# Expert routing in batches inside the causal attention stage, and contiguous block loads in the expert stage

## Chip, core and metric

The kernel runs on one core of one Trainium2 chip. The metric is the device time of one execution in microseconds (us); of several runs the median is quoted. The engines are TensorE (PE, with its weight loads listed apart as PEld), VectorE (DVE), ScalarE (ACT), GpSimd (POOL) and SyncE (SP), which here only issues transfers. Each engine works through its own instruction list in order and waits on semaphores.

## The reference

One layer over 32 x 256 x 512 inputs: dilated attention, causal windowed attention with a residual, and a mixture of 8 experts with a residual. After dilation 4096 tokens of 512 values are left.

```python
h = _L0_tok_ref(x, Wqkv, b_qkv, Wout, b_out)                  # every second segment of 128, 16 heads
h = h + _L0_attn_ref(_layernorm(h), Wq, bq, Wkv, bkv, Wo, bo)  # window 128, 16 meta keys, RoPE
h = h + _L0_ffn_ref(_layernorm(h), router_w, w1, w2, w3)
...
logits = xf @ router_w.T                                  # [4096, 8]
topk_vals, topk_idx = jax.lax.top_k(logits, 2)
topk_weights = jax.nn.softmax(topk_vals, axis=-1)
gate = jax.nn.silu(jnp.einsum('nd,edf->enf', xf, w1))
value = jnp.einsum('nd,edf->enf', xf, w2)
expert_out = jnp.einsum('enf,efd->end', gate * value, w3)
out = jnp.sum(expert_out[topk_idx, tok] * topk_weights[..., None], axis=1)
```

## The kernel before

Three stages follow one another, each in its own block; at the end of a block all engines meet at a barrier. Each engine's order is written out by hand in the block, with software pipelining by `iteration` functions.

**Dilated attention** works on 16 pairs of tiles. On the side POOL splits the experts' first-layer weights into a high and a low half and stores them to `halves_dram`.

**Causal attention** works on 32 tiles of 128 tokens. In iteration i, PE projects tile i, transposes and multiplies the probabilities of tile i-1, projects the output of tile i-2 and computes router logits of tile i-3. DVE takes q and k (`take_q`, `take_k`), the reciprocals of the softmax sums, the norm of the next tile, the router's partial sums (`take_parts`), the rotation (`rope`, L764), the residual sum `b_h` (L791), the scaling of y, the row maxima, and the norm of tile i-2. POOL computes two reciprocal roots (`rstd`, L593), the sine half of the rotation (`rotate`, L599), spreads reciprocals (L606) and moves v (L614). ACT does the exponentials and evictions. SP stores h2 and the normed tile (`xn_dram`) and loads the next h1 and residual. PE's transposes of the rotated q (L888) wait for `rope`, those of k (L892) also for `b_h`, since they share a PSUM bank. Most iterations run in a loop; the last three are written out.

**Experts.** First comes routing over all 4096 tokens at once. DVE finds the two largest logits and their one-hot marks. PE counts, by 33 matmuls with a triangle and with ones, how many tokens of an expert come before each token. DVE turns the counts into slots; slots of an expert form blocks of 128, 71 blocks in all (`NBLOCK`). To get lists of tokens by block, DVE compares rows and blocks (`in_blk` L1273, `in_row` L1275), ACT and POOL mark them, and PE multiplies 64 pairs. Then DVE derives index lists. POOL gathers a block's 128 rows of `xn_dram` by an indirect DMA (`gather`, L1186), four blocks ahead. A block is transposed (L1365), split, multiplied by both halves (L1380) and by w3 (L1395), weighted (`d_y`, L1320), and added to the output rows by an indirect DMA with add (`scatter`, L1203). Expert halves are loaded by POOL (L1161), 16 transfers of 1 MB: ten (`EARLY`) before the lists are made, six after the first four gathers.

## Time and profile before

| | us |
|---|---|
| median of 3 runs (1416.7 to 1418.06) | 1417.1 |
| the profiled execution, its time | 1419.46 |
| its span in the trace | 1417.9 |
| first transposed block of the expert stage (L1365) | 1035.15 |
| steady causal iteration, from 28 starts of L683, 559.7 to 944.5 | 14.25 |
| steady expert block, step of the chain of waits | 5.17 |

PE is busy 94% of the span, DVE 57%, ACT 55%, POOL 43%. Start times are us from the start of the span. A row of the timeline has the start, the duration, engine, line, operation, output and inputs, and in brackets how long the engine idled before and on whom. Shares over the whole span mix three stages that have different limits, so each stretch is read by itself.

### The profile page before, as it was taken

To read this page: it belongs to the slowest core of one execution; us is meant where nothing else is said; L and a number is where in the kernel's file an instruction comes from. 1 tells how busy PE (TensorE), PEld (TensorE's weight loads), DVE (VectorE), ACT (ScalarE), POOL (GpSimd) and SP (SyncE) were. 2 spreads that over 40 slices of the span, in tenths; PEclk is the share of its full clock that TensorE was granted. 3 is DMA by queue.
4 is the path that set the end of the run, shared out by engine and by line. 5 is a ranking of instruction groups with operands and counts; after the bars stand their busy time and mean duration, and the time that the engine had idled before them with its cause. 6 is when DMAs were issued, how large, how long until landed. Compare 5 with 4: busy or idle time off the path is not lost. (4 is left out here: it accounts for less than half of the span.)

```text
span 1417.9 us, 33012 instructions
## 1 busy us (share of the span) xinstructions
PE 1326.6 (94%) x10587; PEld 1053.1 (74%) x10588; DVE 804.3 (57%) x1572; ACT 780.2 (55%) x3012; POOL 606.8 (43%) x733
## 2 busy tenths in 40 slices
PE   6999999999999769999999999995369999999997
PEld 5998889888898647777778777774246666666665
DVE  5645554455545548787877777873733334444333
ACT  6766676766767337777777777773122222222221
POOL 2555645444543222323232323231645555555554
PEclk9999999999999879999999999996579999999999
DMA  7144424332342141222222221221986555565565
GB/s 273 56 139 133 133 96 136 101 111 89 111 133 81 60 172 61 79 69 74 74 71 77 68 78 68 75 68 65 297 230 107 102 103 98 102 104 102 98 104 82
DMA packets 73310, 151.78 MB, mean 107 GB/s; under 512 B 13568, under 2 KB 15232, under 8 KB 72896
## 3 DMA queue, kind: packets, MB, share of 16 engines
q0 software_dynamic: 32032, 79.26, 24.2%
q1 hardware_dynamic: 41248, 72.14, 15.8%
q8 instruction: 17, 0.28, 0.1%
q14 instruction: 13, 0.11, 0.0%
HBM read 81.87 MB, written 69.50 MB: 107 GB/s over the span
## 5 line engine op out<-in xcount | busy, mean ns | idle before, releaser
L668 ACT ACTIVATE b_probs<-b_bank,b_neg_max 128x128 f32<-128x128 f32 x512 | 182.5, 405 | 31.5 <-DVE b_neg_max L773 31.5
L253 ACT ACTIVATE a_probs<-a_bank,a_neg_max 128x64 f32<-128x64 f32 x512 | 153.2, 412 | 77.5 <-DVE a_neg_max L335 77.5
L1380 PE MATMUL d_bank<-halves,d_xg_T_hi 128*128 x568 | 186.3, 409 | 2.3 <-DVE d_xg_T_lo L1304 2.3
L593 POOL TENSOR_TENSOR b_rstd<-b_var,b_minus_half 128x1 f32<-128x1 f32 x64 | 35.2, 550 | 335.4 <-DVE b_var L732 332.7
L387 PE MATMUL a_bank<-a_x_hi,wqkv_hi 128*128 128x256 f32 x512 | 146.6, 286 | 12.9 <-DVE wqkv_lo L294 10.4
L387 PE MATMUL a_bank<-a_x_lo,wqkv_hi 128*128 128x256 f32 x512 | 146.4, 286 | 0.0
L387 PE MATMUL a_bank<-a_x_hi,wqkv_lo 128*128 128x256 f32 x512 | 146.2, 286 | 0.0
L253 ACT ACTIVATION_READ_ACCUMULATOR a_probs<-a_bank,a_neg_max 128x1 f32 x512 | 139.2, 305 | 0.0
L246 ACT ACTIVATE a_k_blk<-a_bank,a_bqk_sb 32x256 f32<-32x256 f32 x256 | 119.5, 467 | 33.3 <-PE a_bank L387 30.1
L1308 DVE TENSOR_TENSOR d_hidden<-d_gate,d_bank 128x256 f32<-128x256 f32 x71 | 29.9, 421 | 185.2 <-ACT d_gate L1133 185.2
L1395 PE MATMUL d_bank<-weights_arena,d_hidden_T 128*128 x284 | 133.7, 593 | 0.5 <-ACT d_hidden_T L1137 0.5
L1203 POOL DMA_INDIRECT out<-d_y,d_idx_out x71 | 113.3, 1596 | 41.3 <-issue 17.2
L668 ACT ACTIVATION_READ_ACCUMULATOR b_probs<-b_bank,b_neg_max 128x1 f32 x512 | 124.7, 243 | 0.0
L1133 ACT ACTIVATE d_gate<-d_bank 128x256 f32<-128x256 f32 x71 | 27.3, 384 | 175.9 <-PE d_bank L1380 175.9
L300 DVE COPY a_probs_T<-a_bank 128x512 f32<-128x512 f32 x64 | 41.4, 686 | 143.3 <-PE a_bank L410 143.3
L1380 PEld LDWEIGHTS d_bank<-halves,d_xg_T_hi 128*128 128x128 f32 x568 | 102.5, 190 | 22.5 <-issue 2.9
L1380 PE MATMUL d_bank<-halves,d_xg_T_lo 128*128 x284 | 112.6, 397 | 0.0
L387 PEld LDWEIGHTS a_bank<-a_x_hi,wqkv_hi 128*128 128x128 f32 x512 | 98.5, 192 | 13.3 <-issue 12.8
L387 PEld LDWEIGHTS a_bank<-a_x_lo,wqkv_hi 128*128 128x128 f32 x512 | 98.6, 193 | 0.6
L387 PEld LDWEIGHTS a_bank<-a_x_hi,wqkv_lo 128*128 128x128 f32 x512 | 98.6, 193 | 0.0
L1186 POOL DMA_INDIRECT d_xg<-xn_dram,d_idx_in x71 | 71.9, 1013 | 60.2 <-POOL d_idx_in L1183 32.8
L175 POOL TENSOR_TENSOR a_h1b<-h_out,small_bo 128x512 f32<-128x512 f32 x32 | 49.4, 1542 | 105.5 <-DVE h_out L343 105.5
(205 smaller groups left out, 3475.1 us busy)
## 6 DMA issues: line engine op xcount, KB each, us to landing
halves<-halves_dram POOLq DMA_DIRECT2D x16, 1024.0 KB, 14.0
a_x_raw<-x_pairs SPq DMA_DIRECT2D x16, 512.0 KB, 4.2
weights_arena<-w POOLq DMA_DIRECT2D x32, 256.0 KB, 3.3
h_dram<-h_out SPq DMA_DIRECT2D x32, 256.0 KB, 2.0
h1b_dram<-a_h1b SPq DMA_DIRECT2D x32, 256.0 KB, 4.2
halves_dram<-chunk_hi POOLq DMA_DIRECT2D x32, 256.0 KB, 2.3
halves_dram<-chunk_lo POOLq DMA_DIRECT2D x32, 256.0 KB, 2.9
next_h<-h_dram SPq DMA_DIRECT2D x32, 256.0 KB, 2.8
```

The source lines that it names most:

```text
L175: pool.tensor_tensor(h1b[a][:], h1[a][:], bo_sb[:], ALU.add).then_inc(h1b_done, 1)
L246: last = nc.scalar.activation(k_blk[r, :, ft, h % 2, :], src.rearrange("p (s k) -> p s k", s=4), ACT.Identity, bias=bqk_sb[r, 4 + ft:5 + ft])
L253: last = nc.scalar.activation(probs[a][:, h, :], bank[2 * a + i][:, (h % 8) * SEG:(h % 8 + 1) * SEG], ACT.Exp, bias=neg_max[a][:, h:h + 1] ...
L300: nc.vector.tensor_copy(probs_T[:, 4 * i:4 * i + 4, :].rearrange("p h q -> p (h q)"), bank[4 + i][:]).then_inc(pT_taken, 1)
L387: last = nc.tensor.matmul(dst, w[:, kt, e:e + P], x[:, kt, :], start=n == 0, stop=n == 3 * KT - 1)
L593: pool.tensor_tensor(out[:], var[:], minus_half[:], ALU.pow).then_inc(done, 1)
L668: last = nc.scalar.activation(probs[:, g, j, :], bank[g][:, j * P:(j + 1) * P], ACT.Exp, bias=neg_max[:, h:h + 1], accum_out=sums[:, h:h + 1])
L1186: pool.indirect_dma_start(xg[slot][:], None, xn_dram, bass.IndirectOffsetOnAxis(idx_in[slot][:, 0:1], 0)).then_inc(xg_in[slot], 16)
L1203: pool.indirect_dma_start(out_dram, bass.IndirectOffsetOnAxis(idx_out[slot][:, 0:1], 0), y[par][:], None, compute_op=ALU.add).then_inc(add ...
L1308: V.tensor_tensor(hidden[par][:], gate[par][:], bank[2 + par][:, PAIR:2 * PAIR], ALU.mult).then_inc(hidden_done, 1)
L1380: last = nc.tensor.matmul(bank[2 + par][:], x[:, kt], w, start=n == 0, stop=n == 3 * KT - 1)
L1395: last = nc.tensor.matmul(bank[6 + par][:], hidden_T[:, ft], w3[:, bass.ds(e * EXP3 + ft * D, D)], start=ft == 0, stop=ft == 1)
```

## The change

Routing moves into the causal stage, in nine batches: tiles 0 to 2, then six times four tiles, then 27 to 29 and 30 to 31. For each batch c:

- DVE picks the two experts (`choose`, two visits of 6 and 7 small instructions) in iterations 4c+6 and 4c+7, between the rotation's cosine half and the reciprocals;
- PE counts (`rank`, up to 5 matmuls, ahead of iteration 4c+8) into bank 6, DVE takes the counts in iteration 4c+8 (`take_ranks` ahead of `take_q`, `pick_slots` later), weights and integer slots in iteration 4c+9;
- POOL makes a token number and a weight for each expert (`expert_weights`, four instructions);
- SP loads the tile's normed rows back (`load_rows`), and POOL writes them, with token and weights, to the rows of both their experts in a new DRAM array `xs_dram` (`scatter_rows`: two small copies and two indirect DMAs without add). It does so at the end of each iteration, ten iterations behind.

An expert owns a fixed region of `CAP` rows in `xs_dram`, so a slot is known without the totals; a row is 521 values. The output projection gets a wait on `q_taken`, which protects bank 6. SP writes pad rows from DRAM to DRAM in iteration 2 (eight transfers), SP and ACT write the tails of the experts' regions at the end. Batches 7 and 8 (tiles 27 to 29, 30 and 31) finish after the causal block. In the expert stage `in_blk`, `in_row`, the lists and the gathers are gone: SP reads a block's 128 rows by one plain transfer at an offset that DVE computes. POOL issues five halves in iterations 2 to 6, three at the end of the causal block, and eight after the last scattered tile. SP loads block 4 and later only after all halves have landed.

The order of DVE in a causal iteration before, from the cosine half of the rotation to the residual sum; `b_qk` holds q and k, `b_rot` the rotated ones:

```order
L759 TENSOR_TENSOR b_rope_c<-b_qk,small_cos 128x640 [waits b_k_taken]
L768 RECIPROCAL b_recip<-b_sums 128x16 [waits b_exp_done]
L736 TENSOR_SCALAR b_xn<-next_h,b_mv,b_rstd 128x512 [waits b_rstd1_done]
L804 COPY b_parts<-b_bank 128x128 [waits b_parts_full]
L764 TENSOR_TENSOR b_rot<-b_rope_c,b_rope_s 128x640 [waits b_sin_done,b_cos_done]
L791 TENSOR_TENSOR b_h<-b_bank,b_resid 128x512 [waits b_h2_stored,b_resid_in,b_wo_full]
```

And now, in an iteration that holds the second visit of `choose`:

```order
L998 TENSOR_TENSOR b_rope_c<-b_qk,small_cos 128x640 [waits b_k_taken]
L533 TENSOR_REDUCE r_top<-r_rest 128x4
L535 TENSOR_TENSOR r_hit<-r_rest,r_top 128x32 [waits r_picked]
L537 TENSOR_TENSOR r_hit_m<-r_hit,small_expert_m 128x32 [waits r_picked]
L539 TENSOR_REDUCE r_choice<-r_hit_m 128x4 [waits r_picked]
L541 TENSOR_TENSOR r_onehot<-small_expert_m,r_choice 128x4x8 [waits r_picked]
L550 TENSOR_TENSOR r_gap<-r_top 128x4 [waits r_ranked,r_exp_gap_done,r_picked]
L551 TENSOR_TENSOR r_chosen<-r_onehot 128x32
L1007 RECIPROCAL b_recip<-b_sums 128x16 [waits b_exp_done]
L975 TENSOR_SCALAR b_xn<-next_h,b_mv,b_rstd 128x512 [waits b_rstd1_done]
L1043 COPY b_parts<-b_bank 128x128 [waits b_parts_full]
L1003 TENSOR_TENSOR b_rot<-b_rope_c,b_rope_s 128x640 [waits b_sin_done,b_cos_done]
L1030 TENSOR_TENSOR b_h<-b_bank,b_resid 128x512 [waits b_h2_stored,b_resid_in,b_wo_full]
```

Seven instructions of a chain through the semaphore `r_picked` stand between the cosine half and the reciprocals, so ahead of the rotation `b_rot` and the sum `b_h`. The first visit has six, and a later iteration has three (weights, slots) behind the norm.

The order of POOL at the end of the causal block before, from the last v move to the first load of halves after the barrier:

```order
L614 COPY b_v<-b_v_next 128x128 [waits b_v_taken,b_pv_full]
L606 COPY b_recip_d<-b_recip 128x4x4x32 [waits b_recip_done]
L593 TENSOR_TENSOR b_rstd<-b_var,b_minus_half 128x1 [waits b_var2_done] x2
L484 UNCONDITIONAL_BRANCH
L1157 UNCONDITIONAL_BRANCH [waits barrier_Pool_Activation_PE_DVE_SP_gather]
L1164 MEMSET d_zero 128x512
L1165 MEMSET c_ones 128x128
L1166 MEMSET c_chosen 128x8
L1167 CAST c_before<-small_before 128x128
L1161 DMA halves<-halves_dram 128x4x512 x10
```

And now, from the last tile but two of batch 6 to the first tile behind the barrier; `r_idx` and `r_xrow` are a tile's slots and rows:

```order
L630 COPY r_idx<-r_slot_u 128x2 [waits r_scattered1,r_slots_done,r_weighed]
L631 COPY r_xrow<-r_meta 128x9
L636 DMA xs_dram<-r_xrow,r_idx 34688x521 [waits r_row_steps,r_xrow_in1]
L636 DMA xs_dram<-r_xrow,r_idx 34688x521
L786 TENSOR_TENSOR b_rstd<-b_var,b_minus_half 128x1 [waits b_var2_done]
L630 COPY r_idx<-r_slot_u 128x2 [waits r_scattered2,r_slots_done,r_weighed]
L631 COPY r_xrow<-r_meta 128x9
L636 DMA xs_dram<-r_xrow,r_idx 34688x521 [waits r_row_steps,r_xrow_in2]
L636 DMA xs_dram<-r_xrow,r_idx 34688x521
L649 DMA halves<-halves_dram 128x4x512 [waits b_kv_full]
L649 DMA halves<-halves_dram 128x4x512 x2
```

Between the last two reciprocal roots stand three tiles' scatters, the first of them shown in the same form as the one that stands here, and behind the second root one more tile and three loads of halves; behind the barrier five more tiles follow in the same way, in front of the last eight loads.

The diff, cut to its core:

```diff
-XROW = D + 2
+XROW = D + 1 + NE
+CAP = T + P
-EARLY = (0, 1, 2, 3, 7)
...
+def choose(nc, dve, r, logits, m8, c, k):
...
+    V.tensor_reduce(r["top"][k][:, js], src, AX.X, ALU.max).then_inc(r["picked"], 1)
+    dve.wait_ge(r["picked"], at + 1)
+    V.tensor_tensor(r["hit"][:, js], src, over_e(r["top"][k]), ALU.is_ge).then_inc(r["picked"], 1)
...
+    V.tensor_tensor(r["onehot"][:, js, k], over_j(m8), over_e(r["choice"]), ALU.is_equal).then_inc(r["picked"], 1)
...
+def rank(nc, pe, r, ranks, c):
...
+    pe.wait_ge(r["chosen_done"], c + 1)
+    nc.tensor.matmul(ranks[:, 0:(n + 1) * NE], r["before_16"][:], r["chosen"][:, js.start:5].rearrange("p j e -> p (j e)"), start=True, stop=False)
+    for j in range(n):
+        last = nc.tensor.matmul(ranks[:, (j + 1) * NE:(n + 1) * NE], r["ones"][:], r["chosen"][:, js.start + j].unsqueeze(1).to_broadcast([P, n - j, NE]),
...
+def scatter_rows(pool, r, xs_dram, c, j, t, slot):
+    pool.wait_ge(r["slots_done"], c + 1)
+    pool.wait_ge(r["weighed"], c + 1)
+    if not isinstance(t, int) or t > 3:
+        pool.wait_ge(r["scattered"][slot], 8 * (t - slot))
+    pool.sem_inc(r["held"], 1)
+    pool.tensor_copy(r["idx"][slot][:], r["slot_u"][:, j]).then_inc(r["row_steps"], 1)
+    pool.tensor_copy(r["xrow"][slot][:, D:XROW], r["meta"][:, j]).then_inc(r["row_steps"], 1)
+    pool.wait_ge(r["row_steps"], 2 * t + 2)
+    pool.wait_ge(r["xrow_in"][slot], 4 * (t - slot) + 16)
+    pool.sem_inc(r["held"], 1)
+    for k in range(2):
+        pool.indirect_dma_start(xs_dram, bass.IndirectOffsetOnAxis(r["idx"][slot][:, k:k + 1], 0), r["xrow"][slot][:], None).then_inc(r["scattered"][slot], 16)
...
 # causal stage, SP
+            iteration(2, True)
+            sp.dma_start(h2_dram[T:T + 3 * P, :], pads[:, 0:D]).then_inc(consts_in, 16)
+            for j in range(SPARE):
+                sp.dma_start(xs_dram[NE * CAP + j * P:NE * CAP + (j + 1) * P, :], pads[(j % 2) * P:(j % 2 + 1) * P, :]).then_inc(consts_in, 16)
...
 # causal stage, POOL
+            for i in range(28, NTILE + 1):
+                iteration(i, i < NTILE, True, True, i < NTILE - 1)
+                if i == 29:
+                    expert_weights(pool, r, small["tok"], 5)
+                scatter_rows(pool, r, xs_dram, (i - 9) // 4, (i - 9) % 4, i - 10, (i - 10) % 4)
+            expert_weights(pool, r, small["tok"], 6)
+            for t in range(23, 26):
+                scatter_rows(pool, r, xs_dram, 6, t - 23, t, t % 4)
             iteration(NTILE + 1, False, False, True, False)
+            scatter_rows(pool, r, xs_dram, 6, 3, 26, 26 % 4)
+            pool.wait_ge(kv_full, NTILE)
+            for e, half in ((2, 1), (3, 0), (3, 1)):
+                load_half(pool, halves, halves_dram, halves_in, e, half)
...
 # causal stage, PE
+                if not known(t) or t < NTILE - 2:
+                    pe.wait_ge(q_taken, t + 3)
...
 # expert stage, SP
+            for t in range(28, NTILE):
+                load_rows(sp, r, xn_dram, t, t % 4)
+            write_pads(sp, range(4))
+            for i in range(4):
+                sp.wait_ge(r["scattered"][i], 2 * 16 * (NTILE // 4))
+            sp.wait_ge(r["pads_in"], 16 * (2 + SPARE + NE))
+            sp.wait_ge(rows_known, 1)
...
+                at = sp.value_load(rows_at[0:1, bass.ds(b, 1)], min_val=0, max_val=NSLOT - P)
...
+                sp.dma_start(xg[slot][:], xs_dram[bass.ds(at, P), :]).then_inc(xg_in[slot], 16)
...
 # expert stage, POOL
+            expert_weights(pool, r, tok, 7)
+            for j in range(3):
+                scatter_rows(pool, r, xs_dram, 7, 1 + j, 27 + j, (27 + j) % 4)
+            expert_weights(pool, r, tok, 8)
+            for j in range(2):
+                scatter_rows(pool, r, xs_dram, 8, 2 + j, 30 + j, (30 + j) % 4)
+            for e in range(4, NE):
                 for half in range(2):
...
-            for c in range(CHUNKS):
-                V.tensor_tensor(in_row[:, part(c)], row_f[:, part(c)].unsqueeze(2).to_broadcast([P, A // CHUNKS, P]),
...
-                pool.indirect_dma_start(xg[slot][:], None, xn_dram, bass.IndirectOffsetOnAxis(idx_in[slot][:, 0:1], 0)).then_inc(xg_in[slot], 16)
```

## Rows read from the trace of the kernel before

**Rows 1.** Windows: stretch, length, busy PE, PEld, DVE, ACT, POOL, sum, mean, clock, DMA.

```profile
560.00:944.50 384.50, 384.50 (x3645) 300.61 (x3641) 302.42 (x595) 294.82 (x1189) 111.15 (x162) 1.00 0.21 73
...
990.00:1035.00 45.00, 11.86 (x97) 10.37 (x97) 33.70 (x53) 4.93 (x5) 27.57 (x23) 0.54 1.06 252
...
1050.00:1055.00 5.00, 5.00 (x22) 3.47 (x21) 1.89 (x6) 1.34 (x3) 3.08 (x4) 1.00 1.38 388
```

**Rows 2.** Chain of waits around routing: start, length, what.

```profile
1008.34 14.47 DVE in_row_buf L1275 x4
...
1031.59 3.42 DMA d_xg<-xn_dram,d_idx_in
...
1035.15 1.10 PE d_bank L1365 x4
```

**Rows 3.** Timeline of one steady causal iteration, start and length in us.

```profile
708.81 0.82 DVE L759 TENSOR_TENSOR b_rope_c<-b_qk,small_cos 128x640 f32<-128x640 f32 x1
...
709.17 2.26 POOL L599 TENSOR_TENSOR b_rope_s<-b_qk,small_sin 128x320 f32<-128x320 f32 x2
...
710.08 0.25 DVE L768 RECIPROCAL b_recip<-b_sums 128x16 f32<-128x16 f32 x1 [0.45 <-ACT b_probs L668]
...
711.20 0.29 DVE L804 COPY b_parts<-b_bank 128x128 f32<-128x128 f32 x1 [0.49 <-PE b_bank L968]
...
711.38 0.60 POOL L606 COPY b_recip_d<-b_recip 128x512 f32<-128x512 f32 x1
...
711.54 1.13 DVE L764 TENSOR_TENSOR b_rot<-b_rope_c,b_rope_s 128x640 f32<-128x640 f32 x1
...
712.59 0.68 DVE L791 TENSOR_TENSOR b_h<-b_bank,b_resid 128x512 f32<-128x512 f32 x1
...
713.19 0.47 PEld L888 LDWEIGHTS b_bank<-small_ident,b_rot 128*128 128x128 f32 x4
...
713.63 0.14 PEld L892 LDWEIGHTS b_bank<-small_ident,b_rot 128*128 128x128 f32 x1
```

**Rows 4.** Timeline, last causal iteration with a rotation.

```profile
953.64 0.81 DVE L764 TENSOR_TENSOR b_rot<-b_rope_c,b_rope_s 128x640 f32<-128x640 f32 x1
```

**Rows 5.** Timeline, POOL in the steady causal iteration.

```profile
700.98 0.29 POOL L614 COPY b_v<-b_v_next 128x128 f32<-128x128 f32 x1
...
708.66 0.55 POOL L593 TENSOR_TENSOR b_rstd<-b_var,b_minus_half 128x1 f32<-128x1 f32 x1 [7.38 <-DVE b_var L732]
```

**Rows 6.** Timeline, POOL at the second gather.

```profile
1032.65 0.21 POOL L1183 COPY d_idx_in<-d_index 128x1 uint32<-128x1 uint32 x1
...
1033.69 1.00 POOL L1186 DMA_INDIRECT d_xg<-xn_dram,d_idx_in  x1 [0.82 <-POOL d_idx_in L1183]
```

**Rows 7.** Instructions by tile, indirect DMA with add: count, ns min/median/max.

```profile
L1203 POOL DMA_INDIRECT out<-d_y,d_idx_out x71: 1557/1597/1652, 1052.6 to 1413.0; - x71
```

**Rows 8.** Timeline, end of the causal block.

```profile
971.21 0.55 POOL L593 TENSOR_TENSOR b_rstd<-b_var,b_minus_half 128x1 f32<-128x1 f32 x1 [4.18 <-DVE b_var L732]
...
989.11 0.17 ACT L661 COPY logits<-b_bank 128x8 f32<-128x8 f32 x1 [1.75 <-PE b_bank L978]
```

**Rows 9.** Instructions by tile, POOL's loads of expert halves.

```profile
L1161 POOL DMA_DIRECT2D halves<-halves_dram x16: 752/795/831, 990.6 to 1042.4; - x16
```

**Rows 10.** Page, DMA issues: count, KB each, median us to landing.

```profile
next_h<-h_dram SPq DMA_DIRECT2D x32, 256.0 KB, 2.8
```

**Rows 11.** DMA issues around the start of the causal stage.

```profile
weights_arena<-w SPq DMA_DIRECT2D x1, 4096.0 KB, 13.8
```

**Rows 12.** Timeline, small instructions of routing on DVE and PE.

```profile
995.52 3.48 PE L1347 MATMUL d_bank<-c_chosen,c_ones 128*128 128x256 bf16 x32
...
1027.51 0.20 DVE L1282 TENSOR_SCALAR c_tile_i<-c_tile_i 128x71 int32<-128x71 int32 x1
...
1027.74 0.20 DVE L1283 CAST c_tile_f<-c_tile_i 128x71 f32<-128x71 int32 x1
```

**Rows 13.** Timeline, fifth block of the expert stage.

```profile
1060.01 0.66 PE L1365 MATMUL d_bank<-small_ident,d_xg 128*128 128x128 f32 x4 [1.39 <-DMA d_xg<-xn_dram,d_idx_in]
```

More of the change, by code:

```diff
@@ L483, in causal_attention @@
+def causal_attention(nc, h1_dram, h1b_dram, h1, h1_stored, wb_parts, small, h2_dram, xn_dram, logits, tables, w3_load, r, xs_dram, pads, halves, halves_dram, halves_in):
     ctx = ExitStack()
@@ new lines, in _ @@
+            pool.tensor_copy(r["before_16"][:], small["before"][:]).then_inc(r["prepared"], 1)
+            pool.tensor_copy(r["base"][:], small["slot_base"][:]).then_inc(r["prepared"], 1)
+            pool.wait_ge(w_split, 1)
+            for i in range(2, 10):
+                iteration(i, True, True, True, True)
+                if i < 7:
+                    load_half(pool, halves, halves_dram, halves_in, (i - 2) // 2, (i - 2) % 2)
+            expert_weights(pool, r, small["tok"], 0)
+            for i in range(10, 12):
+                iteration(i, True, True, True, True)
+                scatter_rows(pool, r, xs_dram, 0, i - 9, i - 10, i - 10)
@@ new lines, in _ @@
+            for i in range(12, 16):
+                iteration(i, True, True, True, True)
+                if i == 13:
+                    expert_weights(pool, r, small["tok"], 1)
+                scatter_rows(pool, r, xs_dram, (i - 9) // 4, (i - 9) % 4, i - 10, (i - 10) % 4)
+            with pool.Fori(4, 7) as u:
+                for k in range(4):
+                    iteration(4 * u + k, True, True, True, True)
+                    if k == 1:
+                        expert_weights(pool, r, small["tok"], u - 2)
+                    scatter_rows(pool, r, xs_dram, u - 3 if k == 0 else u - 2, (k + 3) % 4, 4 * u + (k - 10), (k + 2) % 4)
@@ L804, in take_parts, with iteration @@
                 nc.vector.tensor_copy(parts[:], bank[5][:, PAIR:PAIR + P]).then_inc(parts_taken, 1)
-            def iteration(i, new, mid, late, routed, next_norm):
+            def iteration(i, new, mid, late, routed, next_norm, ranked=None, weighed=None, first=None, second=None):
+                if ranked is not None:
+                    take_ranks(nc, dve, r, bank[0 if known(i) and i > NTILE else 6][:, PAIR:], ranked)
                 if new:
@@ L812, in iteration @@
                     take_k(i)
+                if first is not None:
+                    choose(nc, dve, r, logits, small["expert_m8"], first, 0)
+                if second is not None:
+                    choose(nc, dve, r, logits, small["expert_m8"], second, 1)
                 if mid:
@@ L833, in iteration @@
                     norm_h2(i - 2)
+                if weighed is not None and not new:
+                    take_slots(nc, dve, r, weighed)
             stats_of_h1(0)
@@ L1065, in routed_experts @@
-        which = sb("which", [P, NBLOCK, 2])
-        done_cmp, expert_f = rb("done_cmp", [1, NBLOCK, NE]), rb("expert_f", [1, NBLOCK])
-        expert = sb("expert", [1, NBLOCK], U32)
-        same, others = rb("same", [1, NBLOCK]), sb("others", [1, NBLOCK], U32)
-        idx_in = [sb(f"idx_in{i}", [P, 1], U32) for i in range(4)]
+        ident, expert_m8, up_to, slot_base, tok, col, block_at, others_all = (small[n] for n in ("ident", "expert_m8", "up_to", "slot_base", "tok", "col", "block_at", "others_all"))
@@ L1071, in routed_experts @@
+        expert_f, expert = sb("expert_f", [P, NBLOCK]), sb("expert", [1, NBLOCK], U32)
+        same, others = sb("same", [1, NBLOCK]), sb("others", [1, NBLOCK], U32)
         idx_out = [sb(f"idx_out{i}", [P, 1], U32) for i in range(4)]
         xg = [sb(f"xg{i}", [P, XROW]) for i in range(4)]
-        wsel = [sb(f"wsel{i}", [P, 2]) for i in range(2)]
+        wsel = [sb(f"wsel{i}", [P, NE]) for i in range(2)]
         wg = [sb(f"wg{i}", [P, 1]) for i in range(2)]
@@ L1292, in _ @@
[L1292 to L1296 removed]
+                instruction.then_inc(r["picked"], 1)
+                dve.wait_ge(r["picked"], steps[0])
+            choose(nc, dve, r, logits, expert_m8, 8, 0)
+            choose(nc, dve, r, logits, expert_m8, 8, 1)
```

504 lines of the change are left out of this document (299 added, 205 removed).

## Prediction

> **What bounds the kernel now.** I read the windows first, since the share of busy time over the span mixes stages. In the causal stage (first window of [rows 1]) PE is busy for all of the 384.5 us: 27 iterations of 14.24 us. Whatever makes PE wait or work there lengthens the kernel by the same amount; DVE (302 of 384.5 us) has little room, POOL (111) much. In the routing window (the second of [rows 1]) PE works 11.86 of 45 us at a granted clock of 0.54, so the stretch is set by others. The chain of waits [rows 2] says by whom: DVE comparing rows (14.47 us) until 1022.8, index lists, a gather of 3.42 us, and the first transposes at 1035.15. From there PE is the bound to the end; the expert stage keeps its matmuls, so I cost it at no change, except for one wait: block 4 stands still for 1.39 us, for its gather [rows 13].
>
> So the change has two sides: it shortens the stretch before 1035.15, and it puts work on DVE, PE and POOL into a stage where PE has no idle time.
>
> **Part A: the start of the expert stage.** The lists and the first gather go. What is late next is POOL's own chain of scatters. POOL runs ten iterations behind; when it has done its second-last reciprocal root at 971.21 + 0.55 = 971.76 [rows 8], tiles 22 to 31 are still to scatter. The price of one tile: two copies of 0.21, a gap of 0.82 before the transfer, as ahead of the gather [rows 6], and two indirect transfers of D each, with some 0.15 between them. No row shows a scatter without add. The two nearest are the gather, 1.00 for the same 128 rows [rows 6], and the scatter with add, 1.60 [rows 7]. I take D = 1.05, because the gather has the same number of rows, nearly the same bytes and no arithmetic; with D between 1.0 and 1.6 a tile is 3.4 to 4.6, and I take 3.5. Three groups of weight instructions lie in the chain, four small ones each; at 0.2 to 0.55 apiece, the small copy and the reciprocal root [rows 6, 8], that is 0.8 to 2.2, taken as 1.2.
>
> - 10 tiles x 3.5 = 35.0
> - 3 groups x 1.2 = 3.6
> - one reciprocal root, 0.55
> - three issues of halves x 0.80 = 2.4 [rows 9]
> - the barrier, 0.4: an estimate; the old one lies between 989.28, the end of the logits, and POOL's first load at 990.6 [rows 8, 9], so it is at most 1.3
>
> Sum 41.95: POOL issues its last scatter by 1013.7. It lands 2.4 later (3.42 of the chain less 1.00 of issue [rows 2, 6]). Then SP loads the offset into a register (no row; between a small instruction, 0.2 [rows 12], and a whole transfer, 2.8 [rows 10]; taken as 0.5) and block 0 by a plain transfer of 267 KB: 2.8, as for 256 KB [rows 10], and 0.7 more because eight halves are issued at the same time. Block 0 is there at 1013.7 + 2.4 + 0.5 + 2.8 + 0.7 = 1020.1, against 1035.15: **-15**. With the low ends it is 39.75 and then 5.4, 1016.9, so -18; with D = 1.6 it is 52.95 and then 6.4, 1031.1, so -4.
>
> What else could be late there: DVE's remainder (choice, slots, offsets of the last two tiles), some 40 instructions of 0.23 to 0.25 (1027.51 to 1027.74 in [rows 12]), about 10 us behind a barrier that POOL itself sets at about 971.76 + 17.5 + 1.2 + 0.55 + 2.4 + 0.4 = 993.8 (logits end at 989.28 [rows 8]). That ends near 1004. POOL needs the slots of the last batch at 993.8 + 1.2 + 10.5 + 1.2 = 1006.7, SP the offsets at 1016. Both are hidden, by 2.7 and 12 us; without POOL's chain DVE's would set the start.
>
> **Part B: block 4.** Its 1.39 us go, since blocks no longer need POOL's index copies. But SP loads block 4 only after all halves. Eight halves of 1.05 MB from 1013.7 at 388 GB/s (the third window of [rows 1]) take 21.6; four blocks between them 2.8; some 2 to land: 1040.1. Then 3.3 for the load: 1043.4. Block 4 is due 1060.01 - 1035.15 - 1.39 = 23.47 behind block 0: 1043.6. So it is **-1.4**, with almost no margin; up to 2 could come back.
>
> **Part C: the causal stage.**
>
> - rank: 5 matmuls for a batch at 3.48/32 = 0.109 [rows 12], 0.55 us of PE; the row was at a granted clock near 0.65, so 0.3 to 0.65. Batch 6's falls into idle time of the last iterations; six others lie in the full stretch: 6 x 0.55 = **+3.3** (2 to 4).
> - choose: 13 visits of 6 or 7 instructions in a chain, 7 x 0.235 = 1.65 at most, between the cosine half and the reciprocals. Follow DVE in [rows 3]: the cosine half ends at 709.63; then 0.45 idle. With 1.5 inserted, the reciprocals move from 710.08 to 711.13, the router's parts start at about 712.0 where they had waited 0.49 for PE, and the rotation starts at about 712.3 instead of 711.54. It had overlapped POOL's spread (711.38 + 0.60) and taken 1.13; alone it took 0.81 [rows 4]. Now the spread also starts later and is over by 712.0, so the rotation ends at 713.1, and q's transposes (713.19) are not late; the residual sum ends at about 713.75, and k's transposes (713.63), which also wait for it, are late by some 0.1. 13 x 0.1 = **+1.3** (0 to 4).
> - weights and slots behind the norm, three instructions, counts ahead of q, one: in DVE's idle time of an iteration (14.24 - 11.2), **0**; uncovered, 4 x 0.235 for six batches, 5.6.
> - pads: 2.65 MB on SP's queue in iteration 2, 8.7 us by the old load of 4.19 MB in 13.8 [rows 11]; the load of the next h1 stands behind them. It is asked for an iteration early, so 0 to 4, taken as **+1.5**.
> - scatter in the loop: POOL is idle from 700.98 + 0.29 to 708.66 [rows 5], 7.4 us. A tile takes 3.5, with weights 4.7; at D = 1.6, 5.8: **0**. If it overflowed, the root at 708.66 would be late, the normed tile, and PE.
> - five halves, issued in iterations 2 to 6 before scatters begin: 0.8 each [rows 9] in the same idle time, **0**.
>
> S = 3.3 + 1.3 + 1.5 = **+6.1**, between 2 and 16.
>
> The rotation's 1.13 beside POOL's spread and 0.81 alone [rows 3, 4] says that the two engines get in each other's way. The Trainium skill has a rule for it (SBUF - State Buffer, section "Who interferes with whom"): a VectorE instruction with two inputs in SBUF shares a port pair with GpSimd and waits while GpSimd holds it. The trace agrees, with 0.32 us. By the rule, a visit costs nearly nothing, since it moves the rotation off the spread; without it the rotation keeps its 1.13, a visit costs 0.4, and 13 cost 5 instead of 1.3.
>
> **Sum.** -15 - 1.4 + 6.1 = -10.3. Against the profiled execution of 1419.46 that is 1409.2; that execution lies 2.36 over the median 1417.1, so the median after is about **1407**.
>
> **The rivals.**
>
> 1. *A scatter is as dear as a scatter with add.* For it: the direction is the same, it writes rows to DRAM; against it: no arithmetic, and the gather shows the price of 128 descriptors. D = 1.6, A = -4, sum -4 - 1.4 + 6.1 = +0.7: 1418, no change.
> 2. *Slower: choose is not covered on DVE.* For it: DVE is busy 79% of the stage, and the chain from the cosine half over the reciprocals to k's transposes has less than 0.5 us of slack at each place; if the instructions of the chain cost 0.235 each with nothing hidden, 13 x 1.5 = 19.5, S = 19.5 + 3.3 + 1.5 = 24.3, sum +7.9: 1425. It decides once S is over 16.4. Against it: 0.45 + 0.49 us of idle time lie in the very place, and PE's own wait at 713.19 leaves 0.5.
> 3. *Faster: the causal stage takes it all.* S = 2, D = 1.0: -18 - 1.4 + 2 = -17: 1400. For it: small matmuls at full clock could be half of 0.55, and pads may hide.
> 4. *POOL's scatters are starved while DVE works.* If one needs 3 us in place of 1.05, a tile takes 7.4, the window of 7.4 overflows in each iteration with weights, and the ten tiles at the end cost 39 more: 1446. For it: the same contention that the rotation shows. The Trainium skill speaks for it (the same page and section: GpSimd's writing of descriptors for its own transfers stands still while VectorE holds the port pair in a fast mode). No row here shows it; the gather took its 1.00 [rows 6] where DVE had little to do.
>
> **How the numbers follow.** Forecast 0.45, rival 1 0.20, rival 2 0.18, rival 3 0.12, rival 4 0.05. Some 0.2%, 2.8 us, is what a measurement of this kernel tells from no change. The forecast's own range (A from -18 to -4, S from 2 to 16) is 1400 to 1416. Range 1399 to 1425: it leaves out rival 4, half of rival 2 and a little below rival 3, in all near 0.19. Faster: 0.42 of the forecast, 0.12 and 0.04 of rival 1: 0.58. Same: 0.03 and 0.12: 0.15. Slower: 0.18, 0.05 and 0.04: 0.27.
>
> **What the profile would show.** A right: the first row of transposes of the expert stage less the end of the causal stage is some 15 us shorter; POOL's row of plain indirect transfers has a mean near 1.05; the wait for block 0 names the transfer from `xs_dram`. A wrong by rival 1: that mean is near 1.6. B: block 4's transposes show no idle time of 1.4, and none for `xs_dram`. C right: the steady iteration is longer by about 0.25 us on average, in iterations with rank and choose, and PE's idle time before q's and k's transposes is small; wrong by rival 2: PE idles over 1 us ahead of the k transposes or of whatever follows the reciprocals. Rival 4: POOL's reciprocal root begins late, released by POOL's own work. Most likely to break the forecast: a place behind the moved reciprocals that I have taken as slack, or block 4's load behind the halves.

## The result and the profile after

The changed kernel takes 1424.54 us (median of 5 runs, 1423.26 to 1427.87) against 1417.24 of before (5 runs): a ratio of 1.0054, interval 1.0043 to 1.0065. The forecast was 1407 and faster; it is slower by 7.3 us. The time lies just inside the stated range of 1399 to 1425, at the end that belonged to a rival. The profiled execution took 1425.24, its span is 1423.7.

Two moments cut the span into three parts: the end of POOL's second-last reciprocal root (971.76 before, from [rows 8]) and the first transposes of the expert stage (1035.15, [rows 2]). In the profile after they lie at 980.61 + 0.57 = 981.18 and at 1043.34. Both profiled executions lie above their medians, so the sums below differ by 5.8 where the medians differ by 7.3.

| part of the span, us | before | after | change | forecast |
|---|---|---|---|---|
| up to the root before last | 971.8 | 981.2 | +9.4 | +6.1 |
| from there to the first transposes | 63.4 | 62.2 | -1.2 | -15 |
| from there to the end | 382.75 | 380.4 | -2.4 | -1.4 |
| sum | 1417.9 | 1423.7 | +5.8 | -10.3 |

So the expert stage (the third part) gained what was forecast and 1 us more, the causal stage (the first) lost 3 us more, and the routing stretch, where nearly all of the gain was to come from, gained almost nothing.

**The causal stage.** Timeline of PE in the profile after (start, duration, operation): the first matmuls of the mask in successive iterations. The steps are 14.98, 14.91, 14.64 and 14.24 us: the first two hold a visit of `choose` each, the third the rank; before, each step is 14.24 to 14.26.

```profile
703.74 0.43 PE L1169 MATMUL b_bank<-b_mask,b_ident 32*32 32x512 bf16 x16
...
718.72 0.43 PE L1169 MATMUL b_bank<-b_mask,b_ident 32*32 32x512 bf16 x16
...
733.63 0.43 PE L1169 MATMUL b_bank<-b_mask,b_ident 32*32 32x512 bf16 x16
...
748.27 0.43 PE L1169 MATMUL b_bank<-b_mask,b_ident 32*32 32x512 bf16 x16
...
762.51 0.43 PE L1169 MATMUL b_bank<-b_mask,b_ident 32*32 32x512 bf16 x16
```

The same profile, timeline of the first of these visits, beside the row of POOL's sine half and PE's weight loads behind it (in brackets the idle time before, and on whom). They answer to [rows 3]; the last three rows are of the weight loads.

```profile
711.30 0.82 DVE L998 TENSOR_TENSOR b_rope_c<-b_qk,small_cos 128x640 f32<-128x640 f32 x1
...
711.70 1.98 POOL L792 TENSOR_TENSOR b_rope_s<-b_qk,small_sin 128x320 f32<-128x320 f32 x2
...
712.25 0.65 DVE L535 TENSOR_TENSOR r_hit<-logits,r_top 128x32 f32<-128x32 f32 x1
...
712.94 0.80 DVE L537 TENSOR_TENSOR r_hit_m<-r_hit,small_expert_m 128x32 f32<-128x32 f32 x1
...
713.77 0.19 DVE L539 TENSOR_REDUCE r_choice<-r_hit_m 128x4 f32<-128x32 f32 x1
...
714.45 0.25 DVE L1007 RECIPROCAL b_recip<-b_sums 128x16 f32<-128x16 f32 x1
...
714.87 0.67 POOL L799 COPY b_recip_d<-b_recip 128x512 f32<-128x512 f32 x1 [1.18 <-DVE b_recip L1007]
...
715.18 1.03 DVE L1003 TENSOR_TENSOR b_rot<-b_rope_c,b_rope_s 128x640 f32<-128x640 f32 x1
...
715.59 0.42 PEld L1195 LDWEIGHTS b_bank<-small_ident,b_recip_d 128*128 128x128 f32 x4 [0.35 <-POOL b_recip_d L799]
...
716.27 0.42 PEld L1156 LDWEIGHTS b_bank<-small_ident,b_rot 128*128 128x128 f32 x4 [0.26 <-DVE b_rot L1003]
...
716.87 0.14 PEld L1160 LDWEIGHTS b_bank<-small_ident,b_rot 128*128 128x128 f32 x1 [0.18 <-DVE b_h L1030]
```

Two of the six instructions of the visit take 0.65 and 0.80 instead of about 0.19, both while POOL's sine half runs, until 713.68. The visit lasts 2.4 us, from 712.04 to 714.41, where I had counted 1.5. In all 12 visits in the window of [rows 1] the means of the two are about 0.65 and 0.80. The reciprocals start at 714.45, the spread behind them at 714.87, and PE waits three times in a row: 0.35 for the spread, 0.26 for the rotation, 0.18 for the residual sum. That makes 0.79, and the step is 0.73 longer than a plain one, against the 0.1 of the forecast.

From the first of these mask rows in the stage to the last it is 436.26 us, against 425.45 before: 10.8 more. Of that, 13 visits make 9.1 (0.61 to 0.88 each) and six ranks 1.5 (0.08 to 0.42 each). The table says 9.4 because the stage started 0.7 earlier in this execution and its end is 0.7 shorter. The two kernels below with the same causal stage and other halves need 436.14 and 436.17, so this loss repeats.

**The routing stretch.** Timeline of POOL in the profile after, the rows with a wait, two rows that bound one tile without a wait, and the instruction group of all scatters (count, then ns min/median/max and, in the last line, the time to landing):

```profile
990.36 1.04 POOL L636 DMA_INDIRECT xs_dram<-r_xrow,r_idx  x1 [3.80 <-DMA r_xrow<-xn_dram]
...
992.66 0.19 POOL L630 COPY r_idx<-r_slot_u 128x2 uint32<-128x2 uint32 x1
...
996.08 0.19 POOL L630 COPY r_idx<-r_slot_u 128x2 uint32<-128x2 uint32 x1
...
1013.18 0.98 POOL L636 DMA_INDIRECT xs_dram<-r_xrow,r_idx  x1 [2.34 <-DMA r_xrow<-xn_dram]
...
1027.33 0.98 POOL L636 DMA_INDIRECT xs_dram<-r_xrow,r_idx  x1 [3.52 <-DMA r_xrow<-xn_dram]
...
L636 POOL DMA_INDIRECT xs_dram<-r_xrow,r_idx x64: 959/984/1486, 661.7 to 1028.6; - x64
...
DMA to landing us min/median/max: 2.9/3.2/11.1
```

The chain of waits in the same stretch (start, length, what):

```profile
985.30 4.26 DMA r_xrow<-xn_dram
...
1009.53 11.09 DMA xs_dram<-r_xrow,r_idx
...
1020.70 5.83 DMA r_xrow<-xn_dram
...
1028.62 7.18 DMA xs_dram<-r_xrow,r_idx
...
1037.12 6.08 DMA d_xg<-xs_dram
...
1043.34 1.10 PE d_bank L1556 x4
```

A scatter without add costs POOL 0.98, even a little less than the 1.05 that I took, and a tile 3.42 (992.66 to 996.08), against 3.5. The price was right; what stands between the tiles was not in the sum. The five transfers in this chain make 34.4 of the 62.2 us. POOL waits three times for a tile's rows, 0.84 of it the usual gap: 2.95, 1.5 and 2.7 us too much. The scatter of tile 27 lands 11.09 after its issue; tile 31 uses the same row buffer, so its load starts only then, takes 5.83, and POOL waits. The last scatter lands in 7.18, block 0 in 6.08.

### The profile page after: what moved, and what is told of

Read it like the earlier page. It is cut to its first block, busy times and chain, and to the rows that moved or that the text cites. A ratio compares the mean times of both kernels' runs of the same rounds, so it can differ in the third digit from the quotient of the medians.

```text
span 1423.7 us, 33427 instructions
## 1 busy us (share of the span) xinstructions
PE 1320.6 (93%) x10531; PEld 1041.4 (73%) x10532; DVE 820.3 (58%) x1717; ACT 778.6 (55%) x3016; POOL 584.6 (41%) x751
## 4 chain that ended last, share of the span: by engine, by line
PE 50%; DVE 6%; issue 2%; DMA 2%; POOL 1%; ACT 0%; DVEq 0%; SPq 0%; POOLq 0%
PE d_bank L1571 14%; PE b_bank L1127 10%; PE d_bank L1586 9%; PE b_bank L1185 3%; PE b_bank L1177 2%; PE b_bank L1207 2%; PE d_bank L1556 2%; DVE b_neg_max L1012 2%; DMA xs_dram<-r_xrow,r_idx 1%; PE b_bank L1138 1%; PE b_bank L1156 1%; PE b_bank L1195 1%; PE d_bank L1578 1%; PE b_bank L1169 1%; DMA r_xrow<-xn_dram 1%
## 5 line engine op out<-in xcount | busy, mean ns | idle before, releaser
L902 ACT COPY b_probs_T<-b_bank 128x512 f32<-128x512 f32 x128 | 65.8, 603 | 48.2 <-PE b_bank L1185 48.2
## 6 DMA issues: line engine op xcount, KB each, us to landing
halves<-halves_dram POOLq DMA_DIRECT2D x16, 1024.0 KB, 10.8
```

The costliest lines, as they stand in the source:

```text
L902: nc.scalar.copy(probs_T[:, g, :], bank[g][:]).then_inc(pT_taken, 1)
```

## Experiments on the causal stage

**Another place for choose.** In iterations with a new tile the two visits move behind the residual sum's statistics, ahead of y:

```diff
-                if first is not None:
-                    choose(nc, dve, r, logits, small["expert_m8"], first, 0)
-                if second is not None:
-                    choose(nc, dve, r, logits, small["expert_m8"], second, 1)
                 if mid:
                     reciprocals(i - 1)
...
                     stats_of_h2(i - 2)
+                if new:
+                    choices(first, second)
                 if mid:
                     scale_y(i - 1)
```

> The changed kernel with one edit: in iterations 4c+6 and 4c+7 the visits of choose stand behind the residual sum and its statistics, ahead of the scaling of y, instead of between the cosine half and the reciprocals. In the changed kernel an iteration with a visit takes 14.91 to 14.98 us, a plain one 14.25. Theory (the visit holds up the reciprocals, their spread on POOL and the rotation, at a place where POOL's sine half stretches two of the visit's instructions from 0.18 to 0.65 and 0.80): here DVE has 0.40, 0.48 and 0.46 of idle time right behind the visit and y is needed late, so an iteration with a visit takes 14.25 to 14.35, and the time falls by 13 x 0.65 = 8.5, to 1416 (1414 to 1418). Rival (DVE, busy 85% of the stage, has no room for a chain of 1.5 us anywhere): the time moves by less than 2, 1422.5 to 1426.

1418.62 us, ratio to before 1.0012 (1.0002 to 1.0021): 5.9 less than the changed kernel, so the place costs most of the loss, though less than the 8.5 expected. In the profile the stage, from mask row to mask row, takes 428.70 instead of 436.26: 7.6 of its 10.8 are gone, and the moment of the root before last is 973.81, 7.4 earlier. From the third batch on, the step behind a batch's first visit takes 14.6 and the next one, with the rank in it, 14.55 to 14.68; for an iteration with a visit 14.25 to 14.35 was expected. DVE's timeline there:

```profile
714.12 0.19 DVE L535 TENSOR_TENSOR r_hit<-logits,r_top 128x32 f32<-128x32 f32 x1
...
714.35 0.30 DVE L537 TENSOR_TENSOR r_hit_m<-r_hit,small_expert_m 128x32 f32<-128x32 f32 x1
...
723.85 1.06 DVE L975 TENSOR_SCALAR b_xn<-next_h,b_mv,b_rstd 128x512 f32<-128x512 f32 x1
```

Both instructions are short now. What is left of the loss in the stage is 3.25: some 1.7 in the steps with ranks, and 1.5 one iteration behind the first visits, where the norm of the next tile takes 1.06 instead of 0.45, again beside the sine half. In the first batch, which has no scatters beside it yet, these visits cost nothing. Why the norm is hit from the second batch on is not shown, and it was not taken away separately.

**The place, or what runs beside it?** Two kernels keep `choose` ahead of y and put six instructions, whose results nobody reads, at the old place:

```diff
+            def still(c, k):
+                for n in range(6):
+                    nc.vector.tensor_reduce(r["idle"][n][:], small["tok"][:, 0:32].unsqueeze(2), AX.X, ALU.max).then_inc(r["still"], 1)
+                    dve.wait_ge(r["still"], 12 * c + 6 * k + n + 1)
...
+                for c, k in ((first, 0), (second, 1)):
+                    if c is not None and new:
+                        still(c, k)
                 if mid:
                     reciprocals(i - 1)
```

> The kernel with choose ahead of y, and at the old place, between the cosine half and the reciprocals, six more instructions on DVE in a chain, each with one input in SBUF (reductions over an axis of one element, 128 x 32), whose results nobody uses. It asks whether the place alone or the overlap with POOL's sine half costs the time. Theory (overlap): each takes 0.18 to 0.22 also beside the sine half, the reciprocals come at most 1.3 later, still before POOL is free for their spread, and an iteration costs at most 0.15 more than without them: 13 x 0.1 = 1.3, 1415 to 1419. Rival (the place): they cost nearly what the visits cost there, 0.55 to 0.7 each, 1423 to 1425.

1418.34 us, ratio 1.0011 (1.0001 to 1.0022): the same as without them, and the stage takes 428.23, as without them. The second replaces the reduction by `tensor_tensor(..., tok, tok, ALU.mult)`:

> The same with products of two inputs in SBUF in place of the six reductions, same shape, same chain. Theory (overlap with POOL's sine half): two of the six are stretched to 0.6 to 0.8, as in the changed kernel, the visit takes 2.2 to 2.4 and an iteration 0.6 to 0.7 more: 1423 to 1426, some 8 more than with one input. Rival (the place): the same as with one input, within 2.

1432.35 us, ratio 1.0108 (1.0091 to 1.0125): 14.0 more than with one input, where some 8 was expected; the stage takes 13.8 more. The group of the six in either kernel, by tile (ns min/median/max) and by line (busy us, mean ns), and in the second POOL's sine half beside one visit:

```profile
L1047 DVE TENSOR_REDUCE r_idle<-small_tok x84: 176/186/189, 594.4 to 953.6; 128x32 f32<-128x32 f32 x84
```

```profile
L1047 DVE TENSOR_TENSOR r_idle<-small_tok 128x32 f32<-128x32 f32 x72 | 29.2, 405 | 2.0
...
772.44 2.60 DVE L1047 TENSOR_TENSOR r_idle<-small_tok 128x32 f32<-128x32 f32 x6
...
772.10 1.98 POOL L792 TENSOR_TENSOR b_rope_s<-b_qk,small_sin 128x320 f32<-128x320 f32 x2
...
775.07 0.25 DVE L1007 RECIPROCAL b_recip<-b_sums 128x16 f32<-128x16 f32 x1
```

Six instructions with one input take 0.186 each and 1.29 in all and cost nothing: this is the slack that I had counted on, and it was there. Six of the same size with two inputs take 2.60 and cost an iteration about a microsecond. So neither the place nor the number of instructions made the loss, but two inputs in SBUF beside a POOL instruction that reads SBUF. This is the rule of the Trainium skill (SBUF — State Buffer, section "Who interferes with whom") that the prediction named for the rotation; the runs agree with it, at 0.186 against a mean of 0.405, and here it bears on the added instructions themselves. The test compares a reduction with a product; that one input alone makes an instruction safe is not shown, and the norm above, stretched with one large input, speaks against it.

## Experiments on the routing stretch

**Three halves behind the last tile.**

```diff
-            pool.wait_ge(kv_full, NTILE)
-            pool.sem_inc(pool_held, 1)
-            for e, half in ((2, 1), (3, 0), (3, 1)):
-                load_half(pool, halves, halves_dram, halves_in, e, half)
...
-            for e in range(4, NE):
-                for half in range(2):
-                    load_half(pool, halves, halves_dram, halves_in, e, half)
+            for e, half in [(2, 1), (3, 0), (3, 1)] + [(e, half) for e in range(4, NE) for half in range(2)]:
+                load_half(pool, halves, halves_dram, halves_in, e, half)
```

> The changed kernel, with the three loads of expert halves that POOL issues ahead of the barrier moved behind the last scattered tile, in front of the other eight. In the changed kernel the scatter of tile 27 lands 11.09 us after its issue, the rows of tile 31 (same buffer) are loaded behind it in 5.83, and POOL stands still 2.34 and 3.52 us for rows; the first transposes of the expert stage start at 1043.34. Theory (the scatter is queued behind 3 MB of halves): it lands in 3 to 4 us, both stalls shrink to the usual 0.85, POOL saves its 2.34 of issue there and pays it at the end behind the last tile, and the first transposes start 5 to 7 us earlier, at 1037 (1036 to 1039). Block 4 waits for all halves, now eleven: between no stall and 4 us. Time 1418 to 1423. Rival (something else, rows or pads, holds the chain): the scatter of tile 27 still takes over 8 us and the start moves by less than 2.5.

1428.32 us, ratio 1.0081 (1.0064 to 1.0098). First the landing of the scatters issued from 1004 to 1010, which are tile 27's and the next; then the chain and PE in the routing stretch and a window (length, busy PE, PEld, DVE, ACT, POOL, clock, DMA share, GB/s):

```profile
DMA to landing us min/median/max: 3.3/3.5/3.6
...
1021.56 5.54 DMA xs_dram<-r_xrow,r_idx
...
1029.94 32.19 DMA halves<-halves_dram
...
1036.23 1.08 PE L1551 MATMUL d_bank<-small_ident,d_xg 128*128 128x128 f32 x4 [29.22 <-DMA d_xg<-xs_dram]
...
1066.08 1.12 PE L1551 MATMUL d_bank<-small_ident,d_xg 128*128 128x128 f32 x4 [6.61 <-DMA d_xg<-xs_dram]
...
1066.00:1071.00 5.00, 4.92 (x11) 2.72 (x12) 0.92 (x3) 0.61 (x2) 0.02 (x1) 0.53 0.66 150
```

The mechanism is confirmed: tile 27's scatter lands in 3.3 to 3.6 instead of 11.09, POOL no longer waits for rows of tiles 28 and 31, and from the root before last to the first transposes it takes 57.2 instead of 62.2. The sum is not: eleven halves need until 1062, and block 4 waits 6.61 for them. Behind that wait of PE the granted clock is 0.53 for some 5 us, near the lower of its two levels (1.2 of 2.4 GHz), and the product with w3 takes 3.62 instead of 1.88. The part from the first transposes on is 9.9 longer, twice what the start had gained: 6.8 in the step ahead of block 4 and 2.3 in the step behind it.

**The last eight halves behind block 3.** One line: `pool.wait_ge(xg_in[3], xrows_in + 16)` ahead of the loop that issues them.

> The changed kernel with one edit: POOL issues the last eight loads of halves only when blocks 0 to 3 have landed. In the changed kernel block 0's load takes 6.08 us beside them (2.8 is the median of such a load), the last scatter lands 7.18 after its issue, the first transposes start at 1043.34. Theory (the load shares the DMA engines with 8 MB of halves; the last scatter shares them with the eight pad transfers): block 0 lands in 2.8 to 3.5, the scatter still takes 6 to 8, the first transposes start 2.5 to 3.5 earlier, near 1040.3; the halves then land some 22 after 1041, and block 4, which waits for all of them, stands still for 2 to 5. Time 1421 to 1427, no gain. Rival (the halves do not matter to block 0, the way from DRAM behind a scatter is slow by itself): the load still takes over 5.

1433.11 us, ratio 1.0119 (1.0103 to 1.0136).

```profile
1027.30 4.91 DMA xs_dram<-r_xrow,r_idx
...
1036.85 2.95 DMA d_xg<-xs_dram
...
1069.94 1.12 PE L1557 MATMUL d_bank<-small_ident,d_xg 128*128 128x128 f32 x4 [10.33 <-DMA d_xg<-xs_dram]
```

Block 0 takes 2.95 instead of 6.08 and the last scatter 4.91 instead of 7.18, so the scatter too is slowed by the halves, against my expectation that it is the pads alone. The range of 1421 to 1427 was missed. From the root before last to the first transposes it is 57.4 us instead of 62.2: the eight halves cost the start 4.8. Block 4's wait is 10.33, where 2 to 5 was expected, and the kernel is 8.6 slower than the changed one. The order of halves is a trade between the first block and the fifth.

**Halves on ACT.** With `choose` ahead of y, ACT issues all eleven, and POOL none of them:

```diff
             iteration(NTILE, False, True, True, False)
+            act.wait_ge(kv_full, NTILE)
+            for e, half in ((2, 1), (3, 0), (3, 1)):
+                load_half(act, halves, halves_dram, [r["halves_hw"]] * NE, e, half, True)
...
+            for e in range(4, NE):
+                for half in range(2):
+                    load_half(act, halves, halves_dram, [r["halves_hw"]] * NE, e, half, True)
             exp_of_gap(nc, act, r, 8)
```

> The kernel with choose ahead of y, and all eleven late halves issued by ACT instead of POOL: three behind its iteration 32, eight at the start of the expert stage. Theory (a scatter lands late because it stands behind halves in POOL's queue, not because of the bytes): the scatter of tile 27 lands in 3 to 6 us instead of 11, POOL's waits for rows of tiles 28 and 31 shrink, and as the halves start some 20 us earlier, none is left when block 4 is due. The first transposes come 6 to 9 us earlier than with choose ahead of y alone, and the time is 1407 to 1413. Rival (the DMA engines are full either way: 21 MB in 45 us): rows and scatters get slower by sharing, the start moves by less than 3 and the time is 1415 to 1420.

1429.19 us, ratio 1.0082 (1.0065 to 1.0099), against both expectations and 10.6 more than with `choose` ahead of y alone. Timeline of ACT and POOL, and one piece of the chain of waits:

```profile
1003.64 20.22 ACTq L651 DMA_DIRECT2D halves<-halves_dram  x8
...
989.26 1.02 POOL L637 DMA_INDIRECT xs_dram<-r_xrow,r_idx  x1 [9.86 <-DMA r_xrow<-xn_dram]
...
1024.65 0.22 POOL L616 TENSOR_TENSOR r_w<-r_w,r_exp_gap 128x2 f32<-128x2 f32 x1 [9.61 <-DVE r_w L608]
...
1030.07 13.18 DMA xs_dram<-pads
```

Issuing eight transfers of 1 MB held ACT for 20.22 us. The exponential of the last batch stands behind them, and POOL waits 9.61 for the weights that need it. The chain of waits runs from ACT over DVE's last offsets to the pad rows: they are issued only then, the last of them lands after 13.18, and block 0 waits for it. On POOL's queue the same eight cost 6.04. The three early ones, issued at 975.71, stand beside the load of tile 23's rows, and POOL waits 9.86 for it instead of 3.80.

**A shorter end.** Copies of two or three tiles together, the last root ahead of tiles 25 and 26, rows 23 to 25 ahead of the store, a fifth row buffer for tile 31, three and four halves on ACT, four behind block 3:

```diff
-            for t in range(23, 26):
-                scatter_rows(pool, r, xs_dram, 6, t - 23, t, t % 4)
+            scatter_group(pool, r, xs_dram, 6, [(t - 23, t, slot_of(t)) for t in (23, 24)])
             iteration(NTILE + 1, False, False, True, False)
-            scatter_rows(pool, r, xs_dram, 6, 3, 26, 26 % 4)
+            scatter_group(pool, r, xs_dram, 6, [(t - 23, t, slot_of(t)) for t in (25, 26)])
```

> The kernel with choose ahead of y and a shorter end of routing: POOL makes the copies of two or three tiles together and then issues their transfers (saves a gap of 0.85 and most of the copies per tile); the last reciprocal root stands ahead of tiles 25 and 26; rows 23 to 25 are loaded ahead of the store that they waited behind; tile 31 has a row buffer of its own; ACT issues three halves behind its iteration 32 and four at the start of the expert stage, POOL the last four when blocks 0 to 3 have landed. From 973 for the root before last, nine tiles at 2.3 to 2.6 and the weights give the last scatter at 1004 to 1008, its landing 3 to 6, register and block load 4 to 6: first transposes at 1012 to 1019 against 1035 in that kernel, the rest of the stage 381 to 384. Theory (POOL's chain and the waits in it set the start): 1393 to 1403. Rival (DMA bandwidth sets it): 1405 to 1416.

1415.15 us, ratio 0.998 (0.9971 to 0.999): the theory's 1393 to 1403 was missed, and the time is in the range of the rival, by which DMA bandwidth sets the start. The next run decides between the two. POOL is done with the last tile at 1020.3, but the start is 1034.64:

```profile
1015.65 14.88 DMA xs_dram<-pads
...
1001.86 0.19 POOL L616 TENSOR_TENSOR r_w<-r_w,r_exp_gap 128x3 f32<-128x3 f32 x1 [5.92 <-POOLq L675]
```

The pads, on ACT's queue behind four halves, land after 14.88, and block 0 waits for them. The barrier lets POOL go on 5.92 late. SP had the stores of tile 31 behind row loads that wait for scatters.

**The same with all halves on POOL.** Three behind tile 21, where neither POOL nor its queue has other work, eight behind the last tile as in the changed kernel:

```diff
                 scatter_rows(pool, r, xs_dram, (i - 9) // 4, (i - 9) % 4, i - 10, (i - 10) % 4)
+                if i == NTILE - 1:
+                    pool.wait_ge(kv_full, NTILE)
+                    pool.sem_inc(pool_held, 1)
+                    for e, half in ((2, 1), (3, 0), (3, 1)):
+                        load_half(pool, halves, halves_dram, halves_in, e, half)
```

> The kernel with the shorter end of routing (grouped copies, earlier last root, row loads ahead of stores, choose ahead of y), but no halves on ACT: POOL issues three behind tile 21, where neither its queue nor the DMA engines have anything else for some 10 us, and eight behind the last scattered tile, as the changed kernel does. SP loads row 28 ahead of the last store and row 29 behind the barrier, so that the barrier does not wait for the scatter of tile 25. In the version with halves on ACT the pads landed 15 us after issue, behind them in ACT's queue, and the barrier came at 1001.9. Theory (order in the queues sets the start, not bytes): barrier at 994 to 997, last scatter at 1011 to 1015, pads landed before it, block 0 beside the eight halves 6 us: first transposes at 1021 to 1026 against 1034.6, time 1400 to 1407. Rival (the DMA engines are full): start after 1030, time over 1411.

1403.04 us, ratio to before 0.9895 (0.9876 to 0.9914): the fastest version, 15.1 us under the 1418.13 of before that was measured beside it.

```profile
1009.28 4.78 DMA xs_dram<-r_xrow,r_idx
...
1015.39 6.63 DMA d_xg<-xs_dram
...
1022.15 1.10 PE d_bank L1576 x4
...
971.84:1022.15 50.31, 10.72 (x57) 7.02 (x50) 17.46 (x69) 2.88 (x9) 33.31 (x62) 0.56 0.94 307
```

From the root before last to the first transposes it is 50.3 us, against 62.2 in the changed kernel and the 48.3 of the forecast. The rival of full DMA engines falls: it said a start after 1030. The DMA share of the stretch is 0.94 at 307 GB/s (the last two numbers of the last row); that is no sign of full engines, since the share is 1.38 at 388 GB/s in [rows 1]. In the changed kernel the stretch has 0.93 at 284 GB/s. What changed against the shorter end above is which queue takes what, and in which order; against the changed kernel it is several edits together, and what each of them brings was not taken apart.

**Four halves early, four late.** Four behind the barrier, ahead of tile 27, four behind block 3.

> The same, with the eight halves in two parts: four issued by POOL right behind the barrier, ahead of tile 27, four when blocks 0 to 3 have landed. The first four cost POOL 3 us and 11 us of the DMA engines while tiles 27 to 31 are scattered; the last scatter and block 0 then have the engines for themselves (in the run that held back all eight, 4.91 and 2.95 instead of 7.18 and 6.08), and four halves of 11 us land before block 4 is due. Theory: first transposes 0 to 4 us earlier than with all eight behind the last tile, 1019 to 1025, no wait at block 4; 1398 to 1406. Rival (rows of tiles 29 to 31 and the pads are held up by the four halves): start 2 to 6 later than with all eight at the end.

1408.38 us, ratio 0.992 (0.9901 to 0.994). The theory's 1398 to 1406 was missed; the rival had the start right, 2 to 6 later, but not the cause, as POOL waits for no rows. The four early halves stand ahead of the scatters in POOL's queue:

```profile
1013.65 10.39 DMA xs_dram<-r_xrow,r_idx
```

The last scatter lands after 10.39 instead of 4.78, those issued from 1001 to 1007 after 16.6 (median) instead of 6.9, and the start is at 1028.17 instead of 1022.15. Block 0 has gained by it, 2.92 instead of 6.63, but less.

## Why the prediction was wrong, point by point

**What bounds the kernel.** Right: PE in the causal stage, a chain off PE in the routing stretch, PE behind it. In the routing stretch I took that chain for POOL's instructions; more than half of it is transfers.

**Part A, the start: -15 forecast, -1.2 measured.** The step that failed is the list of terms: it priced POOL's instructions and treated every transfer that they wait for, or that waits for them, as it stands alone. POOL's instructions were right: D 0.98, a tile 3.42, weights 0.8 to 0.9 a group. Missing or too small were 7.1 for three waits for rows (no term at all), 3.8 for the landing of the last scatter (7.18 less 0.96 of issue, against 2.4), 2.6 for block 0 (6.08 against 3.5) and 0.8 between landing and load; the instructions gave back some 0.7. That is 13.6 of the 13.9 by which the part was off. The prediction's list of what else could be late holds DVE's remainder alone; it has no row load in it, and so nothing followed tile 31's buffer to tile 27's scatter, and that to three halves in the same queue. The runs with the halves moved show both causes: 5.0 for the three, 4.8 for the eight. With another order of the same transfers and a shorter end the stretch came to 50.3, near the 48.3 of the forecast, but not by the forecast's sum. The wait for tile 23's rows is told from the order of SP's list, where they stand behind the store of tile 30; it went in the runs that moved them, together with other edits.

A new wait that I had not named: DVE waits 8.00 for the last root, behind three tiles' scatters, and the last batch is chosen later.

```profile
1000.21 0.55 DVE L975 TENSOR_SCALAR b_xn<-b_h,b_mv,b_rstd 128x512 f32<-128x512 f32 x1 [8.00 <-POOL b_rstd L786]
```

It set nothing here: the chain of waits runs past it, over POOL.

**Part B, block 4: -1.4 forecast.** Right, with its lack of margin: the stage from the first transposes on is 2.4 shorter and no block waits. The two runs that only moved halves later paid with a wait of 6.61 and 10.33 at block 4; where four were moved ahead and four behind block 3, it was 0.26.

**Part C, the causal stage: +6.1 forecast, +9.4 measured.** The step that failed is the price of a visit, 0.1: it is 0.6 to 0.9, 9.1 in 13. The 0.235 of an instruction came from routing, from instructions with one input and with no POOL instruction beside them; here two of them took 0.65 and 0.80, and the visit 2.4 instead of 1.5. I also had the rotation leave POOL's spread. It does not: the spread waits for the same reciprocals and moves with it (rotation 1.03 beside it). That alone costs nothing: with six one-input instructions at the place it is 1.03 too, and the step with a first visit stays at 14.24. So the 0.4 a visit that I gave for this case was wrong as well. The sentence on the Trainium skill weighed only the rotation, not the two-input instructions that were put beside the 2.26 us of sine half in [rows 3]. Rank was dearer in the sum than in truth: the iteration with it is 0.1 to 0.4 longer, not 0.55; the row that I took it from had a granted clock of 0.58 (I wrote 0.65), and the stage has 1.00. Pads cost nothing: the iterations behind them take 13.95, 14.24 and 14.26, as before. Scatters in the loop and halves in iterations 2 to 6 cost plain iterations nothing, as forecast: most of these take 14.23 to 14.27.

**The rivals.** Rival 2 gave 1425, near the time, but by luck: it had S = 24.3 with the gain at the start kept; S was 9.4, and the gain was gone. Its mechanism held in part, as a visit was not covered, at some 0.7 instead of 1.5. Rival 1 fell with D = 0.98, rival 3 with S = 9.4. Rival 4 fell as well: the longest of 64 scatters took 1.49, and none needed 3.

## What to carry to other kernels

Cost a chain by its transfers too: for each, what stands ahead of it in its queue, which buffer it waits for, and who shares the engines at that moment. Short instructions with two inputs in SBUF were only short on DVE where POOL did not read SBUF beside them: put them where POOL is idle. A large load that nobody needs yet did best where its queue was empty, not where its engine was.

## What was not expected of the hardware

- Six small reductions with one input fit beside POOL's sine half in 1.29 us, six products with two inputs took 2.60.
- ACT was held 20.22 us by issuing eight transfers of 1 MB, POOL 6.04 by the same eight.
- An indirect transfer without add takes POOL 0.98, one with add 1.57. The one without add lands after 2.9 to 11.1 us; behind three halves in its queue it was 11.1, without them 3.3 to 3.6.
- After a wait of 6.61 us in the expert stage the granted clock was 0.53 for about 5 us, near 1.2 of 2.4 GHz, and the step of the block behind it took 7.49 instead of 5.17: the wait cost more than its length.
